# Up projection of a mixture-of-experts block with stationary weights and moving tokens

## The diff under test

The weights become the stationary operand of the up projection and the tokens the moving one, so that its product comes out with the hidden units on the partitions, in three blocks of 128, 128 and 96. Gate and value are computed one after the other, each with a semaphore of its own, into PSUM tiles of 3 x 128 columns that are cleared once at the start. SiLU and the product work on 384 columns; the product is written to PSUM (`ps_h`), where the transposes wrote before, and the transposes (`turn_of`) are gone. The next job's up projection waits for the product of the one before.

```diff
@@ -161,7 +161,7 @@
         drv = [sb(f"drv{i}", [P, NC, B]) for i in range(STEPS)]
 
         qp = sb("qp", [P, 2, NC, P], F16)
-        hid = sb("hid", [P, H])
+        hid = sb("hid", [P, len(HK), P])
         ht = sb("ht", [P, 2, len(HK), P], F16)
         io = sb("io", [P, GM, ROW])
         x_in = sb("x_in", [P, N])
@@ -194,9 +194,9 @@
         ws = [cols[:, 6 + i:7 + i] for i in range(2)]
 
         ps_rk = pb("ps_rk", [P, NC, B])
-        ps_g = pb("ps_g", [P, 512])
-        ps_u = pb("ps_u", [P, 512])
-        ps_t = pb("ps_t", [P, len(HK), P])
+        ps_g = pb("ps_g", [P, len(HK), P])
+        ps_u = pb("ps_u", [P, len(HK), P])
+        ps_h = pb("ps_h", [P, len(HK), P])
         ps_y = pb("ps_y", [P, N])
         ps_l = pb("ps_l", [P, 512])
         ps_x = pb("ps_x", [P, 2 * NC, P], F16)
@@ -204,12 +204,12 @@
...
@@ -567,12 +567,14 @@
 
             def gate_of(pos, j):
 
-                act.wait_ge(s["up_mm"], pos.jobs(j) + 1)
-                act.activation(hid[:], ps_g[:, 0:H], ACT.Silu, scale=1.0 / (SW * SX)).then_inc(s["sg_rdy"], 1)
+                act.wait_ge(s["gate_mm"], pos.jobs(j) + 1)
+                act.activation(hid[:], ps_g[:], ACT.Silu, scale=1.0 / (SW * SX)).then_inc(s["sg_rdy"], 1)
 
             def hidden_lead(pos, j):
-                act.wait_ge(s["ht_mm"], pos.jobs(j) + 1)
-                act.activation(ht[:, 0], ps_t[:], ACT.Copy).then_inc(s["hth_rdy"], 1)
+                act.wait_ge(s["h_rdy"], pos.jobs(j) + 1)
+                if pos.jobs(j) > 0:
+                    act.wait_ge(s["y_mm"], pos.jobs(j))
+                act.activation(ht[:, 0], ps_h[:], ACT.Copy).then_inc(s["hth_rdy"], 1)
 
             def scores(pos):
 
@@ -669,7 +671,8 @@
         @block.vector
         def _(dve):
             stt, tt = dve.scalar_tensor_tensor, dve.tensor_tensor
-            dve.memset(ps_t[:], 0.0)
+            dve.memset(ps_g[:], 0.0)
+            dve.memset(ps_u[:], 0.0).then_inc(s["up_clear"], 1)
             dve.wait_ge(s["cond_in"], 16)
             dve.tensor_scalar(p[0][:], q[0][:], BETA, -ALPHA, ALU.mult, ALU.add).then_inc(s["p0_rdy"], 1)
             dve.tensor_scalar(q[0][:], q[0][:], 1.0, None, ALU.mult).then_inc(s["q_rdy"], 1)
@@ -904,11 +907,14 @@
 
             def hidden(pos, j):
                 dve.wait_ge(s["sg_rdy"], pos.jobs(j) + 1)
-                stt(hid[:], ps_u[:, 0:H], SH / (SW * SX), hid[:], ALU.mult, ALU.mult).then_inc(s["h_rdy"], 1)
+                dve.wait_ge(s["up_mm"], pos.jobs(j) + 1)
+                if pos.jobs(j) > 0:
+                    dve.wait_ge(s["hts_rdy"], pos.jobs(j))
+                stt(ps_h[:], ps_u[:], SH / (SW * SX), hid[:], ALU.mult, ALU.mult).then_inc(s["h_rdy"], 1)
 
             def hidden_rest(pos, j):
                 dve.wait_ge(s["hth_rdy"], pos.jobs(j) + 1)
-                tt(ht[:, 1], ps_t[:], ht[:, 0], ALU.subtract).then_inc(s["hts_rdy"], 1)
+                tt(ht[:, 1], ps_h[:], ht[:, 0], ALU.subtract).then_inc(s["hts_rdy"], 1)
 
             def shared_out(pos):
                 dve.wait_ge(s["y_mm"], pos.jobs(1) + 1)
@@ -1023,18 +1029,16 @@
                 last.then_inc(s["lg_mm"], 1)
 
             def up_of(pos, j, x, weights):
-                for k in range(NC):
-                    for a, b in PAIRS:
-                        for half, ps in enumerate((ps_g, ps_u)):
-                            last = mm(ps[:, 0:H], x[:, a, k], weights(P, b, (2 * k + half) * H, H),
-                                      start=k == 0 and a == b, stop=k == NC - 1 and a == 1)
-                last.then_inc(s["up_mm"], 1)
-
-            def turn_of(pos, j):
-                pe.wait_ge(s["h_rdy"], pos.jobs(j) + 1)
-                for k, (h0, hn) in enumerate(HK):
-                    last = pe.transpose(ps_t[0:hn, k], hid[:, h0:h0 + hn], ident[:])
-                last.then_inc(s["ht_mm"], 1)
+
+                if pos.jobs(j) > 0:
+                    pe.wait_ge(s["h_rdy"], pos.jobs(j))
+                for half, (ps, done) in enumerate(((ps_g, s["gate_mm"]), (ps_u, s["up_mm"]))):
+                    for c, (h0, hn) in enumerate(HK):
+                        for k in range(NC):
+                            for a, b in PAIRS:
+                                last = mm(ps[0:hn, c], weights(P, b, (2 * k + half) * H + h0, hn), x[:, a, k],
+                                          start=k == a == b == 0, stop=k == NC - 1 and a == 1)
+                    last.then_inc(done, 1)
 
             def down_of(pos, j, weights, first=True, final=True):
                 pe.wait_ge(s["hts_rdy"], pos.jobs(j) + 1)
@@ -1105,7 +1109,6 @@
                         if before:
                             pe.wait_ge(s["y_rdy"], pos.xjobs(-1))
                             down_of(pos, -1, expert(e[-1]))
-                        turn_of(pos, 0)
                     if ffn and i == 2:
                         up_of(pos, 1, qp, shared(1))
                     if ffn and i == 3:
@@ -1115,7 +1118,6 @@
                         if before:
                             pe.wait_ge(s["y_rdy"], pos.xjobs(0))
                         down_of(pos, 0, shared(0), final=False)
-                        turn_of(pos, 1)
                     if routed and i == 3:
                         ranks(group_of(pos.tile - 1))
                     if experts and i == 4:
@@ -1125,15 +1127,12 @@
                         expert_turn(pos, 1)
                     if ffn and i == 5:
                         down_of(pos, 1, shared(1), first=False)
-                    if experts and i == 5:
-                        turn_of(pos, 2)
                     if experts and i == 6:
                         pe.wait_ge(s["x_t_rdy"], pos.xjobs(1, 1, 1))
                         up_of(pos, 3, x_t, expert(e[1]))
                     if experts and i == 7:
                         pe.wait_ge(s["res_rdy"], pos.tiles(1))
                         down_of(pos, 2, expert(e[0]))
-                        turn_of(pos, 3)
                     if routed and i == 7:
                         list_row(group_of(pos.tile - 1) + 1)
                     if last and i == 7:
...
```

More of the change, by code:

```diff
@@ L205, in build @@
         RANK, TOTAL, LIST = GM * E, 2 * GM * E, 2 * GM * E + E
-        names = ("blank cond_in consts_in consts set_up zeroed bias_rdy "
+        names = ("up_clear blank cond_in consts_in consts set_up zeroed bias_rdy "
                  "w_in0 w_in1 w_in2 w_in3 w_in4 w_hi w_lo w_scaled w_lo_pool "
@@ L211, in build @@
                  "qsum psum1 psum3 psum3a psum4 qh_rdy qp_rdy "
-                 "up_mm sg_rdy h_rdy ht_mm hth_rdy hts_rdy y_mm lg_mm sc_rdy route "
+                 "gate_mm up_mm sg_rdy h_rdy hth_rdy hts_rdy y_mm lg_mm sc_rdy route "
                  "chosen_rdy rank_mm idx_rdy list_rdy list_mm todo_rdy "
@@ L279, in piece_lo @@
                                      ALU.subtract).then_inc(s["w_lo"], 1)
-        first_buf = stage_buf + [qp[:].rearrange("p a b c -> p (a b c)").bitcast(F32), hid[:]]
+        first_buf = stage_buf + [qp[:].rearrange("p a b c -> p (a b c)").bitcast(F32), hid[:].rearrange("p k t -> p (k t)")]
         first_pieces = [(coupling[:, k, :], N, cw[:, 0, k, :], cw[:, 1, k, :]) for k in range(NC)]
@@ L1151, in tail_part @@
                     down_of(pos, x - 1, expert(e[x - 1]))
-                    turn_of(pos, x)
             pe.wait_ge(s["set_up"], 1)
+            pe.wait_ge(s["up_clear"], 1)
             for n in range(TILES):
```

## What the kernel has to compute

```python
def derivative(q, p, drive):                    # 4 per step, 64 steps, one after the other
    dq = q - q**3 / 3 - p + drive + tanh(q) @ coupling.T + bias
    dp = 0.08 * (q + 0.7 - 0.8 * p)
...
def expert(x, up_w, down_w):                    # x (tokens, 512), up_w (704, 512), down_w (512, 352)
    gate, value = split(x @ up_w.T, 2)          # each (tokens, 352)
    return (silu(gate) * value) @ down_w.T
...
out = x + shared(state) + sum of weight_e * expert_e(state) over the 2 chosen experts
```

## Baseline

| | before |
|---|---|
| median of 3 runs | 1486.73 us (1484.21 to 1492.04) |
| profiled execution | 1484.95 us, span 1483.1 us |
| TensorE matmuls (PE) | 1290.5 us busy, 87% |
| weight loads (PEld) | 944.1 us, 64% |
| VectorE (DVE) | 1039.3 us, 70% |
| ScalarE (ACT) | 730.8 us, 49% |
| GpSimd (POOL) | 827.0 us, 56% |
| chain that ended last | PE 55%, DVE 16%, DMA 8%, ACT 6%, POOL 5% |

### One profiled run, no edit

How to read it: one execution, slowest core, us unless ns; L and a number is a source line. 1 busy time by engine, 2 the same in 40 slices (tenths; PEclk the granted TensorE clock), 3 DMA queues, 4 the chain that set the end, 5 groups by cost and what they waited for, 6 DMA issues and landing times.

```text
span 1483.1 us, 47286 instructions
## 1 busy us (share of the span) xinstructions
PE 1290.5 (87%) x18500; PEld 944.1 (64%) x18500; DVE 1039.3 (70%) x2636; ACT 730.8 (49%) x1764; POOL 827.0 (56%) x1010
## 2 busy tenths in 40 slices
PE   4776667786999999999999999999999999788885
PEld 3555545564777667766776677667776776454553
DVE  6888987778777977797779777977787776211111
ACT  5767644443555455545554555545544554232332
POOL 6777766555556665556555755575657653421122
PEclk9987888998999999999999999999999999899998
DMA  4444441101222222223222422232223222544343
GB/s 146 124 126 129 125 130 39 30 24 59 66 52 52 74 73 52 52 55 95 52 52 52 109 52 52 52 110 52 52 52 98 54 51 52 170 68 72 57 72 50
DMA packets 80104, 108.87 MB, mean 73 GB/s; under 512 B 28240, under 2 KB 37840, under 8 KB 79888
## 3 DMA queue, kind: packets, MB, share of 16 engines
q1 hardware_dynamic: 63760, 67.77, 16.7%
q0 software_dynamic: 16128, 38.09, 13.0%
HBM read 58.82 MB, written 47.00 MB: 71 GB/s over the span
## 4 chain that ended last, share of the span: by engine, by line
PE 55%; DVE 16%; DMA 8%; issue 8%; ACT 6%; POOL 5%; SPq 2%; POOLq 0%; DVEq 0%; ACTq 0%
PE ps_y L1043 11%; PE ps_g L1029 11%; PE ps_u L1029 11%; PE ps_rk L1005 6%; PE ps_rk L1010 6%; PE ps_rk L1006 6%; DMA result<-y,tok 4%; DMA x_in<-expert_rows 3%; POOL expert_rows L484 2%; PE ps_t L1036 2%; PE ps_x L1062 2%; DVE tanh L716 1%; DVE th L766 1%; DVE q L741 1%; POOL vel L456 1%
## 5 line engine op out<-in xcount | busy, mean ns | idle before, releaser
L1005 PE MATMUL ps_rk<-th,cw 128*128 128x64 f16 x4096 | 290.6, 197 | 114.1 <-ACT th L550 103.4
L1005 PEld LDWEIGHTS ps_rk<-th,cw 128*128 128x128 f16 x4096 | 272.1, 101 | 129.4 <-ACT th L550 107.2
L1043 PE MATMUL ps_y<-w,ht 128*128 (+3 forms) x1224 | 298.4, 390 | 2.2 <-DVE ht L911 2.2
L1006 PE MATMUL ps_rk<-th,cw 128*128 128x64 f16 x4096 | 290.8, 197 | 0.0
L1006 PEld LDWEIGHTS ps_rk<-th,cw 128*128 128x128 f16 x4096 | 265.4, 101 | 6.8
L548 ACT ACTIVATE tanh<-q 128x256 f32<-128x256 f32 x257 | 99.4, 387 | 340.0 <-DVE q L741 214.2
L467 POOL TENSOR_TENSOR p<-p,vel 128x256 f32<-128x256 f32 x192 | 143.1, 746 | 218.4 <-ACT vel L556 138.2
L1029 PE MATMUL ps_g<-w,x_t 128*128 x864 | 260.8, 315 | 2.6 <-ACT x_t L599 2.4
L1029 PE MATMUL ps_u<-w,x_t 128*128 x864 | 260.6, 314 | 0.0
L456 POOL TENSOR_TENSOR vel<-q,p 128x256 f32<-128x256 f32 x256 | 225.2, 880 | 62.3 <-DVE q L741 46.2
L1029 PE MATMUL ps_g<-w,qp 128*128 128x352 f16 x768 | 237.5, 322 | 0.0
(11 more groups left out here) (154 smaller groups left out, 2371.8 us busy)
## 6 DMA issues: line engine op xcount, KB each, us to landing
x_in<-expert_rows SPq DMA_DIRECT2D x72, 256.0 KB, 2.7
result<-res SPq DMA_DIRECT2D x33, 256.0 KB, 3.6
drv<-in_drive SPq DMA_DIRECT2D x64, 128.0 KB, 2.1
res<-in_rows SPq DMA_DIRECT2D x32, 256.0 KB, 2.9
x_in<-in_up SPq DMA_DIRECT2D x20, 256.0 KB, 2.7
y<-in_up SPq DMA_DIRECT2D x20, 256.0 KB, 2.8
x_t<-in_up SPq DMA_DIRECT2D x10, 256.0 KB
x_in<-in_down SPq DMA_DIRECT2D x10, 256.0 KB, 2.6
```

Source lines behind the costliest of these rows:

```text
L1005: mm(ps_rk[:, o], lo, th[:, 0, k], start=o == k == 0, stop=False)
L1006: mm(ps_rk[:, o], hi, th[:, 0, k], start=False, stop=False)
L1043: last = mm(ps_y[:], ht[0:hn, a, k], weights(hn, b, UP + k * N, N), start=first and k == 0 and a == b, stop=final and k == len(HK) - 1 and ...
```

## Measured

Run time went up by 9.7%.

| | before | after |
|---|---|---|
| median | 1489.38 us (4 runs) | 1633.09 us (1630.69 to 1634.22, 4 runs) |
| ratio to before | 1 | 1.0966, 95% interval 1.0928 to 1.1005 |
| span of the profiled execution | 1483.1 us | 1628.9 us |

The kernel became slower by 9.7%, 144 us, where 1492 us was forecast. The page of the kernel after: busy time and share of the span, then the chain that ended last by engine, then groups (busy, mean ns of one, idle time before them).

A forecast was written before the change was run, and what follows sets the result against it. TensorE was taken as the limit in the packed middle: plus 11 us of matmul work, less 6 us of waits, about plus 5 us, giving 1492 us, between 1476 and 1522 us.

The forecast's parts named there:

- TensorE's matmul time decides in the tiles with four jobs each: Packed middle of the run: TensorE busy 194.38 of 200 us, so its price per job decides; waits elsewhere hardly count.
- 72 matmuls of 128 columns take 4.05 us: Up projection of a job: 72 matmuls at 56 ns replace 24 taking 3.6 us, 0.45 us more before removing transposes.
- Weights of 96 columns might load slowly: Up projection, slow side: no row prices these loads; with register addresses, 0.3 us a job would bring 1520 us.
- Addresses from a register: Up projection weight loads, slow side: unpriced by any row; with 96-column weights, 0.3 us a job would bring 1520 us.
- Nothing else on TensorE costs time: Packed part: only 0.12 us a job over some 92 of 136 jobs, plus 11 us, was added as TensorE cost.
- The transposes' 0.33 us a job come back: Behind each up projection: three float32 transposes go, cutting the 0.45 us of added matmul time to 0.12 us a job.
- 6 us of the wait ahead of them: Wait ahead of the transposes, packed part: up to 14 us goes, most returns as tanh waits; 6 us counted as gain.
- If both waits vanished instead: Strongest faster side: gate product ready half a projection earlier, transpose and tanh waits vanish, about 1476 us; no separate chance given.
- The tail gives nothing either way: Tail: TensorE idle 42 of 220 us, waiting on transfers, so the change neither gains nor loses time there.

## Looking back

### Why the prediction was wrong

The forecast was 1492 us, between 1476 and 1522, from 1486.73; the kernel took 1633.09 us against 1489.38, a ratio of 1.0966. The main cause is the computation of the weights' addresses on TensorE's sequencer: with the expert weights of the up projection read at fixed addresses the kernel took 1544.85 us, 88 of the 144 us less. The second cause, 28 us, is a load into registers that the shorter matmuls no longer cover: without it as well the kernel took 1517.17 us. The last 28 us are in part the new order itself, 0.5 us in a tile without routing, and in part a longer tail whose cause stays open. The times of a job below are those of its up projection.

- **TensorE's matmul time decides in the tiles with four jobs each.** Right, and yet this was where the reasoning stopped too early. TensorE does decide, but its time is the longer of two: that of the matmuls and that of the sequencer that feeds them. The price of a job was taken from the first alone.
- **72 matmuls of 128 columns take 4.05 us.** Right for the matmuls: a shared job took 4.04 us, and an expert job 4.02 us once its addresses were fixed. The Trainium skill, on its page "TensorE: Matmul & The Clock Gate", section "Back-to-back issue gap", gives about 81 ns for a matmul of 128 columns in a stream of load and matmul pairs; this trace shows 56 ns, so the measurement decides.
- **Weights of 96 columns might load slowly.** Their loads are shown as 119 to 123 ns (medians) against 96 to 98 ns for 128 columns, but it cost nothing: the 36 matmuls of a half, 12 of them on 96 columns, took 2.01 us, 56 ns each on either width.
- **Addresses from a register: nothing in the sum, and with the 96 columns 0.3 us a job on the slow side.** This is the step that failed. An expert job took 5.99 us instead of 4.02, 2.0 us more. The old order had 16 distinct addresses in a job, since one address served 352 moving columns; the new one has 48, one for each block of 128 or 96 weight columns, each in a high and a low part, for either half and all four blocks of the contraction (2 x 3 x 4 x 2). The sequencer takes 124 ns for each. 16 make 2.0 us, hidden under 3.6 us of matmuls: with fixed addresses the old kernel took 1487.05 us, no change. 48 make 5.95 us, above the 4.02 us of matmuls. With 24 addresses in place of 48 a job took 4.02 us, with 72 it took 9.07 us. In the tail, with 26 of the 72 expert jobs, the 48 addresses cost only 10 of the 88 us, since without them TensorE waits there for rows from memory (32.7 us against 3.0). It could have been read beforehand: the trace of the kernel before has 1152 address computations, and successive ones start 124 ns apart, though each is shown as 46 ns.
- **Nothing else on TensorE costs time: the sum has no other term.** Missed. The sequencer is 17 matmuls ahead when it reaches the load of the next experts' numbers, in either kernel. 17 matmuls of 149 ns cover 2.5 us; 17 of 56 ns cover 0.9 us, and the load with the work on the numbers, which takes 2.4 us in most tiles, leaves a gap of about 1.5 us there. Two things make up this gap: the cover is 1.6 us shorter, and the load itself became 0.8 us longer; in the tiles where load and work took 1.6 us as before, the gap was about 0.7 us. The waits on "issue" were 25.8 us in 23 waits over the whole trace; in the trace of the kernel before, the line of the coupling matmuls that has them shows none.
- **The transposes' 0.33 us a job come back, and 6 us of the wait ahead of them.** The first is right: with neither addresses nor load, a tile without routing took 36.8 us against 36.3; four jobs at 4.02 in place of 3.58 us, less 4 x 0.33 us, give 36.7. The second was not seen: the wait ahead of the transposes (9.7 us from 500 to 1100 us) is gone, but the wait for the tanh rose from 7.0 to 17.4 us in the same stretch. The forecast had most of it come back there; all of it did. (If both waits vanished instead, 24 us off would give about 1474 us, where the forecast says 1476; it has no part in the miss.)
- **The tail gives nothing either way.** Wrong. With up projections of 5.9 us TensorE itself fills the tail (idle for 10 of 239 us), and from the last coupling stage to the end the kernel took 264.4 us, 21 us more. With addresses and load away 13 us of it stayed, and TensorE waited 33.4 us for rows from memory; with 24 addresses a job, and jobs of the same length, the tail took 240.9 us against 243.1 before, and that wait was 23.2 us. Whether the granted clock (0.90 against 0.95 there) or the timing of the transfers causes them was not tried.

### What to carry to other kernels

An engine's instruction stream has a price of its own. Before operands are swapped or matmuls cut shorter, count the distinct register addresses and other sequencer work beside the matmuls, and set their step in the trace, not their shown duration, against the time that the matmuls give them. A sequencer that runs ahead by a number of instructions loses cover in time when each instruction becomes shorter, so a load into registers that was free can turn into a gap.

### What the runs showed of the hardware

- An address computation (FUSED_REGOPS) is shown as 46 ns and occupies TensorE's sequencer for 124 ns; the weight load behind it starts 95 ns after it. An up projection lasts about as long as the longer of the matmuls (4.02 us) and the computations, not their sum: 4.02, 5.99 and 9.07 us with 24, 48 and 72 addresses.
- A weight load through a register is no slower than one at a fixed address: 72 matmuls whose loads share 24 register addresses took 4.02 us, as with fixed ones.
- TensorE's sequencer was 17 matmuls, each with its weight load, ahead at the load of the expert numbers, whether they lasted 149 or 56 ns.
- The loads of weights of 96 columns were shown as 119 to 123 ns, those of 128 as 96 to 98 ns (medians); a matmul with either came every 56 ns.
- The load of the expert numbers was shown as 0.77 us before (median) and as about 1.54 us in most tiles after. Why it became longer was not tried. All 18 loads of over 1.2 us in the kernel after had packets of queue q0 (software_dynamic on the page) under way in their first 300 ns; of the 37 loads before, all shorter, five had, so such packets alone do not decide it.
